# Feed-forward: who rounds the next x tiles, and when

### What does this kernel compute?

```python
def activation_quant(x):            # per row, 8 bits
    s = 127 / clip(max(abs(x), axis=-1), 1e-5)
    return clip(round(x * s), -128, 127) / s
def ffn(x):
    h = silu(bit_linear(x, w_gate)) * bit_linear(x, w_up)   # 512 -> 2048
    h = rms_norm(h, ln_weight)
    return bit_linear(h, w_down)                            # 2048 -> 512
x = x + tanh(g_xattn) * attention(layernorm(x), ctx, ...)
x = x + tanh(g_ffn) * ffn(layernorm(x))
```

### What was edited?

GpSimd no longer makes the integers of x. It rounds the x of tile `t+2` in step `t`, behind the third weighting and in front of the fourth; before, it did both roundings of tile `t+1` in step `t`, behind the first weighting. ScalarE makes the integers of tile `t+1` in step `t`, behind the third SiLU and in front of the rounding of the hidden values. The waits are those of before, moved along.

```diff
@@ gpsimd: round_x @@
                 nc.gpsimd.tensor_scalar(xc[:, i, :], xc[:, i, :], xst[:, i, 12:13], MAGIC, ALU.mult, ALU.add).then_inc(xs_done["round"], 1)
-                if not isinstance(t, int) or t >= 2:
-                    wait(pool, xT_in[i], x_landed(t - 2, i))
-                wait_apart(pool, xs_done["round"], t + 1, pool_passed)
-                nc.gpsimd.tensor_scalar(xq[:, i, :], xc[:, i, :], -MAGIC, None, ALU.add).then_inc(xs_done["int"], 1)
@@ gpsimd: step @@
                 if now:
                     weighted(t, i, 0)
-                if x1_ and not (isinstance(t, int) and t == 0):
-                    round_x(t + 1, 1 - i)
                 if x2:
                     quant_x(t + 2, i)
                 if now:
                     weighted(t, i, 1)
                     weighted(t, i, 2)
+                if x2:
+                    round_x(t + 2, i)
+                if now:
                     weighted(t, i, 3)
@@ scalar @@
+            def x_int(t, i):
+                wait(act, xs_done["round"], t + 1)
+                wait(act, xT_in[i], x_landed(t - 2, i))
+                nc.scalar.activation(xq[:, i, :], xc[:, i, :], ACT.Copy, bias=-MAGIC).then_inc(xs_done["int"], 1)
@@ scalar: step @@
                     silu(t, i, 2)
+                if x1_ and not (isinstance(t, int) and t < 1):
+                    x_int(t + 1, 1 - i)
                 if last:
                     hidden_round(t - 1, 1 - i)
```

### What does the profiler show before the change?

How to read it: one execution, slowest core, us unless ns; L and a number is a source line. 1 busy time by engine, 2 the same in 40 slices (tenths; PEclk the granted TensorE clock), 3 DMA queues, 4 the chain that set the end, 5 groups by cost and what they waited for, 6 DMA issues and landing times. The chain is left out here.

```text
span 2109.2 us, 39078 instructions
## 1 busy us (share of the span) xinstructions
PE 2029.1 (96%) x13818; PEld 1357.0 (64%) x13850; DVE 1517.4 (72%) x3912; ACT 1012.0 (48%) x2292; POOL 338.6 (16%) x380
## 2 busy tenths in 40 slices
PE   4789999999999999999999999999999998999998
PEld 2556777777777777777777777777777773444443
DVE  5776766676666666677777777777766677888885
ACT  6643343434444444444434343434333336888886
POOL 0000000000000000000000000000000005888885
PEclk9899999999999999999999999999999999999999
DMA  9323343434344434354545464545443363444444
GB/s 300 96 74 66 91 91 91 91 93 89 92 91 93 90 92 91 91 111 111 114 107 119 103 121 101 120 102 121 81 101 73 91 153 70 108 108 111 110 112 93
DMA packets 520868, 219.34 MB, mean 104 GB/s; under 512 B 469888, under 2 KB 473984, under 8 KB 520576
## 3 DMA queue, kind: packets, MB, share of 16 engines
q1 hardware_dynamic: 520704, 217.17, 45.0%
HBM read 82.84 MB, written 23.07 MB: 50 GB/s over the span
## 5 line engine op out<-in xcount | busy, mean ns | idle before, releaser
L636 ACT ACTIVATE QK<-ps 128x512 f16<-128x512 f32 x256 | 152.8, 597 | 955.6 <-PE ps L1082 955.6
L1082 PE MATMUL ps<-xcT,w_k 128*128 128x256 f16 x3072 | 380.4, 274 | 9.4 <-DVE w_q L847 9.4
L1093 PE MATMUL ps<-w_v,xcT 128*128 128x512 f16 x1536 | 373.8, 381 | 12.4 <-DVE VO L815 10.0
L1134 PE MATMUL ps<-w_o,OT 128*128 128x512 f16 x1536 | 375.9, 381 | 6.9 <-DVE w_o L847 6.9
L1082 PE MATMUL ps<-xcT,w_q 128*128 128x256 f16 x3072 | 379.7, 274 | 2.0 <-DVE w_q L847 2.0
L1082 PEld LDWEIGHTS ps<-xcT,w_q 128*128 128x128 f16 x3072 | 301.8, 98 | 91.7 <-DVE w_q L847 2.5
L1082 PEld LDWEIGHTS ps<-xcT,w_k 128*128 128x128 f16 x3072 | 302.2, 98 | 46.0 <-DMA xcT<-xsplit 9.5
L914 DVE SCALAR_TENSOR_TENSOR QK<-ps,QK 128x512 f16<-128x512 f32 x256 | 176.7, 690 | 189.7 <-ACT QK L636 189.3
L644 ACT ACTIVATE Pf<-ps,nb_,bscl 128x256 f32<-128x256 f32 x512 | 283.0, 561 | 34.8 <-DVE nb_ L894 34.5
L1134 PEld LDWEIGHTS ps<-w_o,OT 128*128 128x128 f16 x1536 | 150.9, 98 | 187.4 <-issue 10.5
L919 DVE SCALAR_TENSOR_TENSOR OT<-ps,OT 128x256 f16<-128x256 f32 x256 | 108.7, 424 | 189.9 <-ACT OT L651 189.9
(11 more groups left out here) (145 smaller groups left out, 1887.7 us busy)
## 6 DMA issues: line engine op xcount, KB each, us to landing
area<-in_x_dram SPq DMA_DIRECT2D x32, 512.0 KB, 4.2
area<-in_ctx_dram SPq DMA_DIRECT2D x16, 512.0 KB, 3.9
PT<-Ps SPq DMA_TRANSPOSE x512, 2.5
x<-area SPq DMA_DIRECT2D x16, 512.0 KB, 3.0
VO<-in_L_ffn_w_gate_dram SPq DMA_DIRECT2D x32, 256.0 KB, 3.0
VO<-in_L_ffn_w_up_dram SPq DMA_DIRECT2D x32, 256.0 KB, 3.0
VO<-in_L_ffn_w_down_dram SPq DMA_DIRECT2D x32, 256.0 KB, 3.0
out_dram<-area SPq DMA_DIRECT2D x32, 256.0 KB, 2.4
```

The costliest lines, as they stand in the source:

```text
L1082: done = nc.tensor.matmul(QKp[i % 2][:, side * S:(side + 1) * S], w[:, i // Q, pw, kt, i % Q * P:(i % Q + 1) * P], xcT[:, par, side, pm, k ...
L1093: done = nc.tensor.matmul(bank[:, :], xcT[:, par, 1, pm, kt, t * P:(t + 1) * P], w_view["v"][:, group, pw, kt, :], start=(kt == 0 and (pm, ...
L1134: done = nc.tensor.matmul(Yp[t][:, :], OT[:, i % 2, po, t * P:(t + 1) * P], w_view["o"][:, i // Q, pw, i % Q, :], start=(i == 0 and (po, p ...
```

### How long did it take before?

| | |
|---|---|
| time, median of 3 runs | 2114.21 us (2111.42 to 2114.7) |
| the profiled execution | 2110.97 us, its span 2109.2 us |
| TensorE (PE) busy over the span | 2029.1 us, 96% |
| VectorE (DVE) busy | 1517.4 us, 72% |
| ScalarE (ACT) busy | 1012.0 us, 48% |
| GpSimd (POOL) busy | 338.6 us, 16% |
| 1850 to 1920 us, feed-forward: PE busy | 68.40 of 70 us, granted clock 1.00 |
| the same stretch: DVE, ACT, POOL busy | 59.60, 59.81, 57.22 us |

### Did it help?

Faster: a run takes 0.56% less time than it did.

The kernel after takes 2100.24 us, median of 4 runs (2099.41 to 2103.53), against 2113.84 us of the kernel before in the same comparison (4 runs, 2111.42 to 2114.7). The ratio is 0.9944 with a 95% interval of 0.9931 to 0.9956: 0.56% faster. The profiled execution of the first took 2103.53 us, the slowest of its four, and that of the kernel before 2110.97 us, less than any of its four timed runs, so their spans differ by 7.6 us only.

A forecast was written before the change was run, and what follows sets the result against it. The prediction took TensorE to bound the feed-forward, with x late through GpSimd's double rounding: 0.216 us a tile over 24 tiles, 5.2 us, filling, draining and attention unchanged, from 2114.21 to 2109.0 us, range 2106.0 to 2113.0.

The forecast's parts named there:

- TensorE is the bound, and it idles only once a tile, for the transposed x: Feed-forward: TensorE's first gate product waits for the transposed x, starting 2.5 us after the transpose's issue; GpSimd's double rounding sets this start.
- GpSimd's weightings come about 1 us earlier, which loosens VectorE, but neither is the bound: Feed-forward tile: GpSimd's weightings about 1 us earlier would loosen VectorE; neither engine was taken as the bound.
- The copy costs about 0.6 us on ScalarE and fits into 1.06 us of idle time: ScalarE's new 512-column copy: about 0.6 us, estimated from a 1024-column copy of 1.04 us; it fits the idle time, delaying nothing.
- The transpose comes 2.3 us earlier: Transpose of x: integers ready at about 1903.7 instead of 1906.02, so it lands some 2.3 us earlier.
- By the time of the copy the rounding, done one step ahead, is long finished: GpSimd's rounding of x, one step ahead, was claimed to be long finished when ScalarE's copy runs.
- A tile gains 10.716 less 10.50 us, times 24 tiles, 5.2 us in all: Distance between down products: 10.716 us a tile against 10.50 with x early; 0.216 us times 24 is 5.2 us.
- The tile of 10.50 us that served as the free one: Tile from 1796.15 to 1806.65, whose x was there early; its 10.50 us was the distance compared with 10.716.
- Filling the pipeline doesn't change: Filling ahead of the loop: claimed unchanged, so no gain was counted there.
- Draining it doesn't change: Draining behind the loop: claimed unchanged, so no gain or loss was counted there.
- The way to a slower time, ScalarE too late for the hidden rounding: ScalarE's copy delays the hidden rounding: 0.3 us a tile reaching TensorE adds 7.2 us, 2121.4; slower by over 0.2%: chance 0.07.

### Why was the prediction wrong, and where it was right?

The forecast was 2109.0 us with a range of 2106.0 to 2113.0, by a gain of 5.2 us in the loop and of nothing elsewhere. The direction came as forecast; the time, 2100.2 us, lies below the range.

The main cause of the 0.56%: before, a feed-forward tile was set by a closed chain through GpSimd and VectorE that took 10.716 us (4.594 us from GpSimd's first weighting to its second, with the two roundings of x between them, and 6.121 us from there back to the next first weighting). TensorE needs 10.36 us. With the roundings out of that stretch TensorE sets the tile, 29 tiles gain 9.07 us, and the filling in front of them 3.0 us; 0.8 to 1.1 us are lost at the end. That it is the chain and not the lateness of x is shown by two runs. The kernel before with one VectorE operation moved into an idle stretch, and the roundings left as they were, gained 8.0 us in the loop and took 2105.2 us against 2112.7. The kernel after with three useless GpSimd operations where the roundings had stood took 2119.5 us against 2112.3 of before, though x was issued early.

Point by point, each time what the prediction said and then what the runs showed:

- TensorE is the bound, and it idles only once a tile, for the transposed x. The second half was read rightly; the first was the wrong step. TensorE's gap was where the delay of another chain came out. The releaser of a wait names the last link and not what sets the rhythm. The sign was in the trace: VectorE waited 1.28 us in each tile for GpSimd's second weighting, and GpSimd 0.23 us for VectorE's sum of squares. The Trainium skill, page "Perfetto Trace Analysis", section "Optimization Strategy", says to find the gaps on the engine that one optimises for, and the instruction that updates the semaphore that it waits for there. In this trace one such step leads to the transpose, as the prediction had it, and only the further steps, to GpSimd, VectorE and round to GpSimd, show the cause.
- GpSimd's weightings come about 1 us earlier, which loosens VectorE, but neither is the bound. This put at nothing what was the gain of the loop: these two were the bound. From GpSimd's first weighting to its second it took 4.594 us before and 3.767 us after.
- The copy costs about 0.6 us on ScalarE and fits into 1.06 us of idle time. Right: it took 0.62 us, and the hidden rounding still had a wait, 0.21 us in the tile looked at.
- The transpose comes 2.3 us earlier. Right: it is issued 0.6 instead of 3.0 us behind the start of the down product.
- By the time of the copy the rounding, done one step ahead, is long finished. Right, and more important than it was taken for. With the integers on ScalarE but the rounding at its old place, ScalarE waited 1.48 us in each tile and a chain of 10.73 us took the place of that of 10.72: 2111.8 against 2112.7 us, the same within noise. And with both operations moved forward but kept on GpSimd, a chain of 11.49 us arose and the kernel took 2134.8 us against 2112.7. The second of these chains wasn't foreseen, and that the change as made avoids it was luck.
- A tile gains 10.716 less 10.50 us, times 24 tiles, 5.2 us in all. This is the term that was mis-sized. The tile of 10.50 us that served as the free one was itself held by 0.14 us; the two tiles ahead of it took 10.36, which is also 48 times the 0.216 us between matmuls. The full size is 309.51 less 300.44, 9.07 us over 29 tiles. With it the sum gives 2105.1 us, just below the range.
- Filling the pipeline doesn't change. Wrong: the third tile's x, for which TensorE waited 4.00 us, comes earlier, worth 3.0 us.
- Draining it doesn't change. Nearly: no instruction there changed, but the rest behind the loop took 25.1 and 25.3 us against 24.26. The last 16 matmuls took 5.98 and 6.17 us against 5.13, at a mean granted clock of 0.60 and 0.58 over them against 0.70, all between the levels of 1.2 and 2.4 GHz; TensorE had stood idle for 4.7 to 4.8 us ahead of them in all three traces. Why the clock was lower after the change is not shown.
- The way to a slower time, ScalarE too late for the hidden rounding, didn't come in the change as made. A relative of it did when the rounding of x stayed at its old place: ScalarE's copy waited for it, and all that stands behind the copy on ScalarE came late.
- What remains: the three pieces make 11.3 us, and the medians differ by 11.6 and 13.6 us in two comparisons. The kernel before has medians from 2112.0 to 2113.8 us in its four comparisons, and the attention, which the change doesn't touch, differs by 3 us between two traces; the rest is of that size.

### What carries over to other kernels?

When every tile of a loop has the same small gap on the busiest engine, cut the tile at one engine's instructions and follow the waits, and the order of each engine's own program, round until they meet themselves; if the loop closes without the busy engine, its length is the tile, and taking any operation off it shortens the tile, down to the next bound. Size a gain from the engine's own rate (matmuls times their distance, or the shortest tile at the very start of the loop, before the slack is used up), not from a tile that merely waits less. When moving work, look at who comes behind it in program order on both engines: here either half of the change made a new closed chain, and only both together had none above TensorE's 10.36 us.

### What did the runs show of the hardware?

GpSimd and VectorE disturb each other in small ways, and these decided some tenths. The 512-column f32 to bf16 operation on GpSimd took 1.65 to 1.74 us in the kernel before, where VectorE's centring of x began 0.7 to 0.8 us into it, and 1.50 us with both roundings moved forward, where no centring fell into it. In the run with two useless operations it took 1.50 us with the centring in it, and it was VectorE that paid; its centring came 0.9 to 1.0 us into GpSimd's operation:

```profile
1903.04 1.50 POOL L1384 TENSOR_SCALAR w_k<-xcT 128x512 bf16<-128x512 f32 x1
...
1904.05 0.77 DVE L1480 TENSOR_SCALAR csplit<-area,small 128x512 f32 x1
1904.51 0.35 POOL L1356 TENSOR_TENSOR small<-small 128x1 f32<-128x1 f32 x1
```

The centring took 0.77 to 0.86 us against 0.51 in the kernel after, and ended 0.28 us behind GpSimd's operation both at 1904.82 and, a tile later, at 1915.28. The Trainium skill, page "SBUF — State Buffer", section "Who interferes with whom", says that of a two-port VectorE operation and a GpSimd one the first to issue holds the shared pair for the whole instruction and the other is blocked. If the centring is such an operation, the run just shown fits, as it ended at the same distance behind GpSimd's operation whenever it had begun. Two other kernels don't: in the kernel before the centring took its usual 0.49 us and ended 0.46 us ahead of the rounding, and the rounding was the longer one, by 0.15 to 0.24 us; with three useless operations the centring began 0.25 to 0.34 us into the last, took 0.55 to 0.65 us and ended 0.6 us ahead of it, which took 1.50 us. Why the one or the other pays wasn't tried.

GpSimd's subtraction that writes bf16 took 1.50 us for 512 columns, its multiplication and addition that writes f32 0.69 us; whether the type or the operation makes the difference wasn't separated. ScalarE makes the bf16 copy in 0.62 us.
